# Retrieval stage of a decoder: three tiles in four fetch their embeddings, one stays dense

## The diff under test

Tiles are taken in groups of four. The fourth keeps the dense way. The other three fetch: the indices are decoded on VectorE, and GpSimd issues an indirect DMA for each of the 32 picks, which brings for each of 128 tokens one row of 512 floats (down and up embedding side by side, 256 KB in all) into one of 16 row slots. VectorE takes the dot product of the down half with the token's row, ScalarE applies Silu and scales an identity matrix to a diagonal, and TensorE adds up half times diagonal to the output (`mix`, two products a pick). A slot is released in pairs after its mix. The order of events is laid out in beats of 8 picks (one head); a group is 12 beats. The decoding and the second one-hot move from GpSimd to VectorE, the dense tile uses one buffer of results where there were two, the ring for small products has three banks where it had two, and the dense products share the two banks of the weights.

```diff
+PER_CHUNK = BLOCKS // CHUNKS
+FETCHED = PER_HALF - 1
+FETCHED_TILES = GROUPS * FETCHED
+GOT_ROWS = 16
+RELEASE = 2
+SPARE = 3
+CYCLE = FETCHED * RHEADS
+
+
...
+def retrieval_events():
+
+    plan = {}
+
+    def put(beat, place, kind, *which):
+        plan.setdefault((beat, place), []).append((kind, *which))
+
+    for g in range(GROUPS):
+        at = CYCLE * g
+        for r, (project, sims, s) in enumerate(((-9, -8, -6), (-5, -4, -2), (-3, -1, 1), (0, 2, 4))):
+            t = PER_HALF * g + r
+            put(at + project, 6, "project", t)
+            put(at + project + 1, 5, "queries", t)
+            put(at + sims, 7, "sims", t)
+            put(at + sims + 1, 5, "sims_copy", t)
+            for n in range(RHEADS * SIDES):
+                put(at + s + n // 4, 2 * (n % 4) + 1, "keys", t, n)
+            for n in range(RHEADS):
+                put(at + s + 2, 2 * n, "pairs", t, n)
+            put(at + s + 2, 7, "shift", t)
+            put(at + s + 3, 1, "places", t)
+            for n in range(3):
+                put(at + s + 3, 2 + n, "codes", t, n)
+            put(at + s + 3, 5, "exp", t)
+            put(at + s + 3, 6, "picked", t)
+            put(at + s + 4, 3, "weights", t)
+        for r, (gate, rise, hide) in enumerate(((-3, -3, -1), (0, 1, 3), (5, 6, 7), (10, 10, 12))):
+            n = g if r == FETCHED else FETCHED * g + r
+            put(at + gate, 6, "gate", n, r)
+            put(at + rise, 7, "rise", n, r)
+            put(at + gate + 1, 6, "gated", n, r)
+            put(at + hide, 4 if rise + 1 == hide else 1, "multiplied", n, r)
+            put(at + hide, 7, "hide", n, r)
+        for r in range(FETCHED):
+            i = FETCHED * g + r
+            first = RHEADS * i
+            put(first - 2, 6, "rows", i)
+            put(first - 1, 5, "rows_copy", i)
+            put(first + RHEADS + (2 if r == 0 else 1), 2, "add", i, r)
+            put(at + 1 + j, 6, "dots", g, j)
+            put(at + 2 + j, 5, "silu", g, j)
+            put(at + CYCLE + 1 + j, 5, "out", g, j)
+        put(at + 8, 5, "turn", g)
+        for n in range(BATCHES):
+            put(at + 9 + n, 0, "lanes", g, n)
+            put(at + 9 + n, 3, "marks", g, n)
+            put(at + 9 + n, 6, "weave", g, n)
+            put(at + 10 + n, 4, "blend", g, n)
+        put(at + CYCLE + 9, 6, "add", g, FETCHED)
+    for g in range(GROUPS + 1):
+        at = CYCLE * g + 13
+        for beat, place, kind in ((0, 7, "mean"), (1, 3, "centre"), (1, 6, "squares"), (2, 6, "var"), (3, 5, "root"), (3, 7, "inverse"), (3, 7, "spread"), (4, 3, "scale")):
+            put(at + beat, place, kind, g)
+    for i in range(FETCHED_TILES):
+        for h in range(RHEADS):
+            k = RHEADS * i + h
+            for n in range(TOP):
+                plan.setdefault((k, n), []).insert(0, ("dot", k, n))
+            plan.setdefault((k + 1, 0), []).append(("live", k))
+            plan.setdefault((k + 1, 1), []).insert(0, ("weigh", k))
+            for n in range(TOP):
+                put(k + 1, 1 + n // 2, "mix", k, n)
+    return [event for place in sorted(plan) for event in plan[place]]
...
+        got = sb("r_got", [P, GOT_ROWS, 2 * DIM])
+        active = sb("r_active", [P, BLOCKS, P])
+        second_hot, first_hot = sb("r_second_hot", [P, LANES, KEYS]), sb("r_first_hot", [P, LANES, 2 * BLOCKS])
+        diagonal = sb("r_diagonal", [P, TOP, P])
+        rows = sb("r_rows", [P, 2, DIM])
+        scratch = sb("r_scratch", [P, 2, DIM])
...
+        y_ps = ctx.enter_context(banks(nc, "r_psum_y", [P, 3, GROUP], F32))
+        w_ps = ctx.enter_context(banks(nc, "r_psum_weights", [P, 2, GROUP], F32))
+        m_ps = ctx.enter_context(banks(nc, "r_psum_ring", [P, SPARE, GROUP], F32))
...
+            @block.gpsimd
+            def _(pool):
+                for i in range(FETCHED_TILES):
+                    pool.wait_ge(decoded, searched[fetched_tile(i)] + 1)
+                    for n in range(PICKS):
+                        k = PICKS * i + n
+                        if k >= GOT_ROWS and n % RELEASE == 0:
+                            pool.wait_ge(summed, k - GOT_ROWS + RELEASE)
+                        nc.gpsimd.indirect_dma_start(out=got[:, k % GOT_ROWS, :], out_offset=None, in_=io["L3_ffn_tables"],
+                                                     in_offset=bass.IndirectOffsetOnAxis(ap=index[:, i % FETCHED, n:n + 1], axis=0)).then_inc(arrived[k % GOT_ROWS], 16)
 
...
+                    elif kind == "mix":
+                        k, n = which
+                        i = k // RHEADS
+                        pe.wait_ge(diagonal_ready, TOP * k + n + 1)
+                        for c in range(FC):
+                            last = nc.tensor.matmul(y_of(i, 0)[:, c * P:(c + 1) * P], got[:, (TOP * k + n) % GOT_ROWS, DIM + c * P:DIM + (c + 1) * P], diagonal[:, n, :],
+                                                    start=False, stop=(k % RHEADS == RHEADS - 1 and n == TOP - 1), skip_group_check=True)
+                        last.then_inc(summed, 1)
...
+                        if g and j < 2:
+                            pe.wait_ge(blended, BATCHES * g)
...
+                    elif kind == "live":
+                        k = which[0]
+                        act.wait_ge(dot_ready, TOP * (k + 1))
+                        nc.scalar.activation(act_w[:, k % 2, :], dot[:, k % 2, :], ACT.Silu).then_inc(live_ready, 1)
+                    elif kind == "mix":
+                        k, n = which
+                        if n == 0:
+                            act.wait_ge(weighted, k + 1)
+                        if k:
+                            act.wait_ge(summed, TOP * (k - 1) + n + 1)
+                        nc.scalar.activation(diagonal[:, n, :], chip.c(C_ID), ACT.Copy, scale=act_w[:, k % 2, n:n + 1]).then_inc(diagonal_ready, 1)
...
+                    elif kind == "dot":
+                        k, n = which
+                        at, i = TOP * k + n, k // RHEADS
+                        if at % PICKS == 0:
+                            dve.wait_ge(*read_of("rows", i))
+                        if n == 0 and k >= 2:
+                            dve.wait_ge(diagonal_ready, TOP * (k - 1))
+                        dve.wait_ge(arrived[at % GOT_ROWS], 16 * (at // GOT_ROWS + 1))
+                        if at >= 2:
+                            dve.wait_ge(dot_ready, at - 1)
+                        nc.vector.tensor_tensor_reduce(scratch[:, at % 2, :], got[:, at % GOT_ROWS, 0:DIM], rows[:, i % 2, :], 1.0, 0.0, ALU.mult, ALU.add,
+                                                       dot[:, k % 2, n:n + 1]).then_inc(dot_ready, 1)
+                    elif kind == "weigh":
+                        k = which[0]
+                        dve.wait_ge(live_ready, k + 1)
+                        own = act_w[:, k % 2, :]
+                        tt(own, own, share[:, k // RHEADS % 2, k % RHEADS, :], ALU.mult).then_inc(weighted, 1)
...
+                        if kind == "lanes":
+                            made(tt(second_hot[:, :, :], chip.c(C_IOTA).rearrange("p (o n) -> p o n", o=1).to_broadcast((P, LANES, KEYS)), lanes(1, KEYS), ALU.is_equal))
+                            continue
+                        then(tt(first, chip.c(C_PAIRED, 2 * BLOCKS).rearrange("p (o n) -> p o n", o=1).to_broadcast((P, LANES, 2 * BLOCKS)), lanes(0, 2 * BLOCKS), ALU.is_equal))
+                        tt(first, first, lanes(2, 2 * BLOCKS), ALU.mult).then_inc(lanes_ready, 1)
...
+    tables = np.concatenate([a["L3_ffn_down_embed"], a["L3_ffn_up_embed"]], axis=1)
+    io["L3_ffn_tables"] = np.pad(tables, ((0, KEYS * KEYS - EMBEDS), (0, 0)), mode="edge")
...
```

More of the change, by code:

```diff
@@ L3692 @@
 TURN = P // SLOT
-LANES = SLOT // 2
+LANES = 8
 CHUNKS = 8
[L3695 to L3713, removed]
-        for j in range(CHUNKS):
[L3715 to L3720, removed]
@@ L3726, in retrieval_ffn @@
     rc = RINNER // P
-    order = retrieval_slots()
+    events = retrieval_events()
+    uses = {"gate": ("gate",), "rise": ("up",), "sims": ("sims_0", "sims_1"), "project": ("project",), "rows": ("rows",), "mean": ("mean",), "var": ("var",), "spread": ("spread",)}
     ring = {}
-    for kind, t, n in order:
-        for use in {"gate": ("gate", "up"), "sims": ("sims_0", "sims_1"), "project": ("project",), "mean": ("mean",), "var": ("var",), "spread": ("spread",)}.get(kind, ()):
-            ring[(use, t)] = len(ring)
+    for kind, *which in events:
+        for use in uses.get(kind, ()):
+            ring[(use, *which)] = len(ring)
+    searched = {t: n for n, t in enumerate(which[0] for kind, *which in events if kind == "picked")}
+    adds = {tuple(which): n + 1 for n, which in enumerate(which for kind, *which in events if kind == "add")}
     with ExitStack() as ctx:
@@ L3742, in retrieval_ffn @@
         sums = sb("r_sums", [P, RHEADS, TOP, TOP])
[L3743 to L3746, removed]
+        at_f, rank, code = (sb("r_" + n, [P, SIDES, RHEADS, TOP]) for n in ("at", "rank", "code"))
```

(184 more changed lines are left out.)

225 lines of the change are left out of this document (95 added, 130 removed).

## What the kernel has to compute

```python
def _L3_ffn_ref(hidden_states, w_queries, keys, down_embed, up_embed, w_gate, w_up, w_down):
    b, t, d = hidden_states.shape
    h, nk, _, n = keys.shape
    k = TOP_K
    q = (hidden_states @ w_queries.T).reshape(b, t, 2, h, n)
    sim = jnp.einsum('btphn,hkpn->pbthk', q, keys)
    sx, ix = jax.lax.top_k(sim[0], k)
    sy, iy = jax.lax.top_k(sim[1], k)
    all_scores = (sx[..., :, None] + sy[..., None, :]).reshape(b, t, h, k * k)
    all_idx = (ix[..., :, None] * nk + iy[..., None, :]).reshape(b, t, h, k * k)
    scores, pos = jax.lax.top_k(all_scores, k)
    indices = jnp.take_along_axis(all_idx, pos, axis=-1)
    de = down_embed[indices]
    ue = up_embed[indices]
    ew = jnp.einsum('btd,bthkd->bthk', hidden_states, de)
    ew = jax.nn.silu(ew) * jax.nn.softmax(scores, axis=-1)
    experts_states = jnp.einsum('bthk,bthkd->btd', ew, ue)
    mlp = jax.nn.silu(hidden_states @ w_gate.T) * (hidden_states @ w_up.T) @ w_down.T
    return mlp + experts_states
...
x = _layernorm(x + _L3_ffn_ref(x, ...), axis=-1)
```

## The kernel as it stood

| | before |
|---|---|
| median of 3 executions | 10456.57 us |
| lowest, highest | 10445.11, 10476.30 us |
| profiled execution: its time, its span | 10466.0 us, 10464.2 us |
| PE (TensorE) busy over the span | 8774.6 us (84%) |
| DVE (VectorE) busy | 5572.0 us (53%) |
| ACT (ScalarE) busy | 4189.2 us (40%) |
| POOL (GpSimd) busy | 2222.1 us (21%) |
| first `dots` product of the retrieval stage | 8964.0 us |
| last piece of `out` products in the chain | 10423.01 us, for 18.07 us |

### One profiled run, no edit

The page is one execution under the profiler, slowest core; times in us unless marked ns, Lnnn a source line. Parts: engine busy times, 40 slices in busy tenths (PEclk is TensorE's granted clock), DMA queues, the critical chain, the costliest instruction groups (busy, mean ns, idle before and its releaser), DMA issues. The chain is left out here.

```text
span 10464.2 us, 134852 instructions
## 1 busy us (share of the span) xinstructions
PE 8774.6 (84%) x51394; PEld 5200.4 (50%) x51506; DVE 5572.0 (53%) x9096; ACT 4189.2 (40%) x6715; POOL 2222.1 (21%) x2590
## 2 busy tenths in 40 slices
PE   4888583985898979999996988889886999999999
PEld 1222242652333346646643544444343444799998
DVE  6777441014776736526634887765544666343343
ACT  3666230111555546415622676652221444222221
POOL 1010112011111001101100443330000110566665
PEclk8888675985999989999997998989886999999999
DMA  3222142111222100000000000000001322100000
GB/s 67 41 41 41 36 66 78 65 57 39 41 41 41 24 22 1 4 13 7 1 4 14 1 1 1 1 3 8 6 1 29 58 45 44 44 1 1 1 1 17
DMA packets 161954, 263.21 MB, mean 25 GB/s; under 512 B 38699, under 2 KB 78485, under 8 KB 159543
## 3 DMA queue, kind: packets, MB, share of 16 engines
q1 hardware_dynamic: 155175, 240.91, 11.4%
q0 software_dynamic: 6144, 13.64, 0.4%
HBM read 165.30 MB, written 75.53 MB: 23 GB/s over the span
## 5 line engine op out<-in xcount | busy, mean ns | idle before, releaser
L819 ACT ACTIVATE probs<-scores 128x1024 f32<-128x1024 f32 (+4 forms) x960 | 868.4, 937 | 873.6 <-PE scores L696 618.4
L908 DVE TENSOR_REDUCE row_max<-ring 128x1 f32<-128x512 f32 (+3 forms) x1792 | 1025.4, 628 | 238.5 <-PE ring L670 213.5
L696 PE MATMUL scores<-query_stack,key_stack 99*128 99x512 bf16 (+3 forms) x2816 | 846.2, 391 | 164.4 <-DVE levels L930 77.8
L716 PE MATMUL outputs<-probs,head_values 128*32 128x512 f32 (+3 forms) x5632 | 778.5, 627 | 101.3 <-ACT probs L816 98.6
L3950 POOL TENSOR_SCALAR r_second_hot<-constants,r_picks_t 128x128 f32<-128x128 f32 x1024 | 662.2, 664 | 431.2 <-DVE r_picks_t L4027 431.2
L816 ACT ACTIVATE probs<-levels,quant 128x1024 f32<-128x1024 uint8 x512 | 612.7, 1233 | 330.3 <-DVE levels L930 327.0
L930 DVE TENSOR_SCALAR levels<-scores 128x1024 uint8<-128x1024 f32 x512 | 607.7, 1220 | 181.4 <-PE scores L696 149.3
L670 PE MATMUL ring<-key_stack,query_stack 96*128 96x512 bf16 (+3 forms) x1792 | 607.9, 382 | 62.5 <-DMA key_stack<-normed_parts 39.9
L696 PEld LDWEIGHTS scores<-query_stack,key_stack 99*128 99x128 bf16 x2816 | 256.6, 103 | 684.6 <-DVE levels L930 278.6
L3676 DVE TENSOR_TENSOR_SCAN ssm_pre<-ssm_pre,added 128x1024 f32<-128x1024 f32 x256 | 571.0, 2271 | 33.2 <-ACT ssm_pre L3634 33.2
L3891 ACT ACTIVATE r_active<-r_psum_dots 128x512 f32<-128x512 f32 x256 | 152.7, 597 | 999.4 <-PE r_psum_dots L3811 995.3
(11 more groups left out here) (657 smaller groups left out, 16553.3 us busy)
## 6 DMA issues: line engine op xcount, KB each, us to landing
joined_heads<-heads_out SPq DMA_DIRECT2D x512, 32.0 KB, 2.0
expert_w<-in_L_ffn_w SPq DMA_DIRECT2D x16, 1024.0 KB, 11.5
quant_parts<-parts SPq DMA_DIRECT2D x48, 256.0 KB, 5.2
query_stack<-quant_parts SPq DMA_DIRECT2D x48, 256.0 KB, 8.6
key_stack<-quant_parts SPq DMA_DIRECT2D x48, 256.0 KB, 8.4
query_stack<-cross_parts SPq DMA_DIRECT2D x48, 256.0 KB, 8.2
normed_parts<-parts SPq DMA_DIRECT2D x48, 256.0 KB, 4.8
query_stack<-normed_parts SPq DMA_DIRECT2D x48, 256.0 KB, 8.6
```

Source lines behind the costliest of these rows:

```text
L696: last = nc.tensor.matmul(out[:, off:GROUP], keys, q_stack[0:rows, h, half * GROUP + off:(half + 1) * GROUP], start=True, stop=not edge)
L716: last = nc.tensor.matmul(o_ps[SLOT * i:SLOT * (i + 1), half % out_banks, off:GROUP], vals, probs[0:k_rows, n % 2, i // 2, i % 2, off:GROU ...
L819: nc.scalar.activation(dst, s_ps[0:k_rows, 2 * (e % 2):2 * (e % 2) + 2, off:GROUP], ACT.Exp, scale=scale).then_inc(probs_ready, 1)
L908: nc.vector.reduce_max(row_max[:, i, qt, at:at + 1], src[:, 0:cols], AX.X).then_inc(ring_read, 1)
```

## Forecast, written ahead of the run

TensorE, GpSimd and VectorE, each at 110 to 120 us a group, with waits make 140; eight groups take 1120 us, filling and draining 40: 1160 for 1477, about 317 us gained, so 10140 us, range 10030 to 10290.

## Timing with the edit

Change in run time: -3.9%.

The changed kernel takes 10057.41 us (median of 4 executions, 10042.93 to 10061.42) where the kernel before took 10466.43 us in the same session: a ratio of 0.9609, interval 0.9588 to 0.9629, or 409 us off. The forecast was 10140 us, 10030 to 10290.

A forecast was written before the change was run, and what follows sets the result against it.

The forecast's parts named there:

- three times 21.6 us off: Last stage, TensorE: each fetched tile drops 36.4 us of chunks and weight batches and adds some 14.8 us of mixes.
- TensorE's work: Last stage: a group of three fetched tiles and one dense needs 120 us of TensorE, where it needed 185.
- GpSimd's gathers: Last stage: GpSimd issues 96 gathers per group, 1.25 us apart as in the expert stage, 120 us.
- one of three bounds of like height: Last stage: TensorE, GpSimd and VectorE each need 110 to 120 us a group and pass small pieces in program order.
- VectorE at about 109 us: Last stage, per group: 72 us before, less lanes and blends, plus 96 dot products at 0.48 us, decoding and second one-hot.
- the group at 140 us: Last stage: a group of four tiles expected at 140 us rather than 120; eight groups take 1120 us.
- the passing of pieces between engines: Last stage: three engines hand on small pieces; a slot frees only after dot, Silu, diagonal and mix; part of 140 over 120.
- The fall of the clock: Last stage: waits should cost TensorE some of its granted clock, 1.00 before; part of 140 us a group over 120.
- The way to a slower kernel: TensorE's gaps drop its clock to the lower level all stage: 240 us a group, kernel 10940 us; slower had chance 0.05.
- Filling and draining: Start and end of the last stage, outside the eight groups: another 40 us.

## Looking back

### Why the prediction was nearly right

The main cause: 24 of the 32 tiles no longer multiply all 4096 embeddings, and a group of four tiles falls from 185 us of TensorE work to 119 (measured, see below), where the prediction reckoned three times 21.6 us off. With 64.5 us a group of such work put back (repeats of the products that add up the fetched rows, all else as changed) the kernel took 10479.94 us against 10479.23 for the one before, a ratio of 1.0004, and a group 185.6 us. And the gain ends where GpSimd's issuing of gathers begins: one gather every 1.344 us, 96 of them to a group, 129 us. With half of the products for fetched rows left out, 166 us of TensorE work, a group still took 129 us and the kernel 10048.88 us, 9 less; with every second gather left out and all TensorE work kept a group took 121.7 us and the kernel 9954.08, 103 less. With half of the bytes in each gather a group took 126 us and the kernel 10028.02, 29 less, so the transfer isn't the bound.

- TensorE's work. The prediction put a group at 120 us after the change (185 before). With every second gather left out TensorE was busy 0.977 of a group of 121.7 us, 119 us; in the changed kernel it was busy 121 us (0.94 of 129). Right.
- GpSimd's gathers. The prediction took 1.25 us a gather from the expert layer earlier in the program, 120 us a group, as one of three bounds of like height. Measured: 1.344 us, 129 us. The usual gather is still 0.95 us and 0.30 us of gap; 0.07 us came from issues longer than that (mean 1.016 for a median of 0.947 us) and 0.03 from waits for a slot. That this is the bound, and not one of three, is what the prediction didn't say.
- VectorE at about 109 us. Measured: busy 528.09 of 700 us, 0.75 of 129, or 97 us. Each dot product took 0.42 us and not the assumed 0.48, which is 6 of the 12 us; the rest of the difference was not traced to an operation. It had room, and waited for landings.
- The step that was mis-sized is the group at 140 us, 20 us above the bound for the passing of pieces between engines and the lower clock. It measured 129 us: 120 us of plain issuing, some 6 of longer issues, and only 3 us (0.03 x 96) of waits for slots. Sixteen slots freed in pairs keep GpSimd issuing nearly back to back. With slots freed eight at a time a group took 143 us and the kernel 10153.56 us. That this lies near the forecast is chance, for the changed kernel frees them in pairs.
- The fall of the clock was there and small: 0.97 granted from 9100 to 9800 us where it had been 1.00, so nearly all of the stretch at the upper of its two levels. No run shows that it cost time, since TensorE wasn't the bound: with half of the products for fetched rows left out it fell to 0.91 and a group was no longer. The way to a slower kernel, the lower level for the whole stage, did not come.
- Filling and draining were put at 40 us. Measured: 17 us from the first product to the first gather (8955.0 to 8971.8) and 33 us from the last gather to the end of the last up product (10003.9 to 10037.1), 50 us.

The sum: 8 x 11 = 88 us too much for the groups and 10 too little for filling and draining leave 78 us of the 83 between the forecast of 10140 us and 10057. The forecast had also counted from the first product with the down rows (8964.0 us), while the stage's first product came at 8952.5 us before and at 8955.0 after.

### What to carry to other kernels

When a dense product over a whole table is exchanged for fetches, count the fetches first: here 1.25 to 1.34 us of GpSimd for each indirect DMA of 128 rows, and leaving out 166 us of TensorE work did not change it. An estimate from these numbers for the share of tiles to fetch: all four of a group would take 128 x 1.344 = 172 us of issuing, two of four some 185 - 2 x 21.6 = 142 us of TensorE, and three of four take 129; no run tried the other two. GpSimd's busy share (75% of the 700 us) hid that it was nearly full, because each gather is followed by a 0.30 us gap that belongs to it; look at the distance between starts, not at busy time. A coarser release of shared slots cost 96 us here, so free them as soon as their last reader is done when the issuing engine is the bound. And where layers ahead vary by tens of microseconds, read the pace of a stage inside it: in two kernels whose medians differed by 9 us, 700 us held 520 gathers each, so their pace was the same.

### What the runs showed of the hardware

The longer gathers go together with certain VectorE operations (L4134 belongs to the decoding of indices, L4182 is the second one-hot). The timeline of the changed kernel around two of them (start, duration, operation):

```profile
9696.78 0.95 POOL L3858 DMA_INDIRECT r_got<-in_L_ffn_tables,r_index  x1 [0.30 <-issue]
...
9700.42 0.69 DVE L4134 TENSOR_TENSOR norm_squares<-r_rank,constants 128x512 f32<-128x512 f32 x1
9700.71 1.21 POOL L3858 DMA_INDIRECT r_got<-in_L_ffn_tables,r_index  x1 [0.31 <-PE r_psum_y L3915]
...
9718.03 1.22 DVE L4182 TENSOR_TENSOR r_second_hot<-constants,r_picks_t 128x1024 f32<-128x1024 f32 x1
9718.89 1.17 POOL L3858 DMA_INDIRECT r_got<-in_L_ffn_tables,r_index  x1 [0.30 <-issue]
```

Over 444 gathers counted from 9200 to 9800 us, the 38 that ran beside the one-hot of line 4182 took 1.13 us on average and the 21 beside line 4134 took 1.14; both operations read two tiles of SBUF. The 19 gathers with nothing on VectorE took 0.946, the 23 beside the reduction of line 4140 (one input) 0.945, and the 10 beside the normalisation's operations that read one input from PSUM (lines 4211 and 4221) 0.945. A gather often ran beside several operations, so the plainest count is by kind: 30 gathers, those 19 among them, ran beside no operation with two SBUF inputs, and none of them took longer than 0.948 us. This is what the Trainium skill describes in the page "SBUF — State Buffer", section "Who interferes with whom": a VectorE instruction with two SBUF inputs contends with a GpSimd instruction that reads SBUF, one with at most one SBUF input outside its two-port modes doesn't. If a gather, which reads its indices from SBUF, counts as such a GpSimd instruction, the trace agrees with that rule, at about 0.19 us a gather for lines 4182 and 4134. The dot product of line 4066 also reads two SBUF tiles and ran beside 383 of the 444, whose mean was only 1.027 us, so the rule alone doesn't give the size. It is read from one trace; no run isolated it.

From 9100 to 9800 us TensorE was busy 0.94 of the time and granted 0.97 of full clock in the changed kernel, 0.85 and 0.91 with half of the products for fetched rows left out, 0.99 and 0.99 with the removed work put back. Halving a gather's bytes, 2 KB to 1 KB a row, changed its pitch by 34 ns in 1344.
